# Two transformer layers on eight cores: the loads, sums and engine work of the kernel's front reordered

### What is the reference?

```python
def _L0_attn_ref(data, weight, mask):
    block_mask = mask.reshape(nb, 32, kb, 32).astype(jnp.float32).sum(axis=(1, 3)) > 0
    elem_mask = jnp.repeat(jnp.repeat(block_mask, 32, axis=0), 32, axis=1)
    return jnp.einsum('bsk,nk->bsn', data, weight * elem_mask)
...
x = L0_attn_data
x = x + _layernorm(_L0_attn_ref(_layernorm(x), weight, mask))
x = x + _layernorm(_L0_ffn_ref(_layernorm(x), w_gate, b_gate, w_up, b_up, w_down, b_down))
x = x + _layernorm(_L1_attn_ref(_layernorm(x), Wqkv, bqkv, Wo, bo))
x = x + _layernorm(_L1_ffn_ref(_layernorm(x), w_gate, w_up, w_down))
```

### What does the change do?

The four mask chunks are loaded ahead of the four weight chunks, and the mask's row sums are spread and compared in two pairs instead of four chunks. `block_ones` is no longer loaded: GpSimd writes it with memsets. The identity is loaded by ScalarE's queue. The FFN biases are loaded after the first two FFN weight blocks, the attention biases after the first six. ScalarE centres all four tiles (VectorE computes only the negated mean), and normalises all four tiles for the FFN (VectorE did tile 1). TensorE takes the mixing's high part of a chunk ahead of the low part of the chunk before it. The idle-keeping matmuls are re-spread: 12 in each of four places instead of 8 in two, and 10 more before tile 0 of the FFN is transposed. Hunks that only rename semaphores are left out.

```diff
...
 QSCALE = 128.0
 ATT_SCALE = 1.0 / float(P) ** 0.5
 
-WARM_UP, WARM_START, WARM_PROB, WARM_NORMS, WARM_FFN1 = 40, 8, 8, 42, 4
+WARM_UP, WARM_START, WARM_IN1, WARM_PROB, WARM_NORMS, WARM_FFN1 = 40, 12, 10, 8, 42, 4
 
 NS = 8
 NR = 4
...
          + [("att", 0), ("in3", 0), ("ffn1", 0)])
 NORM = {norm: e for e, norm in enumerate(NORMS)}
 
-SCALED = [("in0", 2), ("in1", 0), ("in1", 2), ("in1", 3), ("in2", 0), ("in2", 1), ("in2", 2)]
+SCALED = [*(("in0", t) for t in range(TT)), *(("in1", t) for t in range(TT)), ("in2", 0), ("in2", 1), ("in2", 2)]
 
 
 T_IN0, T_IN1, T_IN2, T_IN3 = 0, TT, 2 * TT, 3 * TT
...
 
         @block.sync
         def _(sp):
-            def load_mix(k):
-                sp.dma_start(maskb[:, k], mask[:, k]).then_inc(mask_loaded[k], 16)
-                sp.dma_start(stage[:, k], w_mix[:, k]).then_inc(mix_loaded[k], 16)
-
             def load_gu(g):
                 r, _ = raw_place(g)
                 if g < 2:
...
                 load_gu(g)
                 load_d(g)
 
-            sp.dma_start(x[:, 0], x_in[0]).then_inc(x_loaded[0], 16)
-            sp.dma_start(x[:, 1], x_in[1]).then_inc(x_loaded[1], 16)
-            sp.dma_start(ident[:], identity).then_inc(ident_loaded, 16)
-            sp.dma_start(ones_blk[:], block_ones).then_inc(ones_loaded, 16)
+            def load_x(t):
+                sp.dma_start(x[:, t], x_in[t]).then_inc(x_loaded[t], 16)
+
+            load_x(0)
+            load_x(1)
             for k in range(KC):
-                load_mix(k)
-            sp.dma_start(x[:, 2], x_in[2]).then_inc(x_loaded[2], 16)
-            sp.dma_start(x[:, 3], x_in[3]).then_inc(x_loaded[3], 16)
-            for dst, src in ((bg, b_gate), (bu, b_up), (bqk, b_qk), (bv, b_v), (bo, b_o)):
-                sp.dma_start(dst[:], src).then_inc(bias_loaded, 16)
-            for g in range(ATT_AT):
+                sp.dma_start(maskb[:, k], mask[:, k]).then_inc(mask_loaded[k], 16)
+            for k in range(KC):
+                sp.dma_start(stage[:, k], w_mix[:, k]).then_inc(mix_loaded[k], 16)
+            load_x(2)
+            load_x(3)
+            load_ffn(0)
+            load_ffn(1)
+            sp.dma_start(bg[:], b_gate).then_inc(bias_loaded, 16)
+            sp.dma_start(bu[:], b_up).then_inc(bias_loaded, 16)
+            for g in range(2, ATT_AT):
                 load_ffn(g)
+            for dst, src in ((bqk, b_qk), (bv, b_v), (bo, b_o)):
+                sp.dma_start(dst[:], src).then_inc(att_bias_loaded, 16)
             wait_gu_split(sp, ATT_AT - 4)
             wait_gu_split(sp, ATT_AT - 3)
             sp.dma_start(attw[:, 0:3 * KC * P], w_qkv).then_inc(attw_loaded, 16)
...
 
             def mask_chunk(k):
 
-                pool.wait_ge(keep_ready, k + 1)
+                pool.wait_ge(keep_ready, k // 2 + 1)
                 pool.wait_ge(mix_loaded[k], 16)
                 G.tensor_tensor(masked_w[:, k].rearrange("p (b c) -> p b c", c=BLK),
                                 stage[:, k].rearrange("p (b c) -> p b c", c=BLK),
...
 
             G.memset(idle[:], 0.0).then_inc(zeros_set, 1)
             G.memset(minus_half[:], -0.5).then_inc(half_set, 1)
+            G.memset(ones_blk[:], 0.0).then_inc(ones_set, 1)
             pool.wait_ge(half_set, 1)
+            pool.wait_ge(ones_set, 1)
+            for b in range(P // BLK):
+                G.memset(ones_blk[b * BLK:(b + 1) * BLK, b * BLK:(b + 1) * BLK], 1.0).then_inc(ones_set, 1)
             for k in range(KC):
                 mask_chunk(k)
             root("mix", 0)
...
                 S.activation(y[:, t], x[:, t], ACT.Identity, bias=neg_mr[:, e:e + 1],
                              scale=1.0 if name == "in0" else rstd[:, e:e + 1]).then_inc(y_ready, 1)
 
+            S.dma_start(ident[:], identity).then_inc(ident_loaded, 16)
             act.wait_ge(half_set, 1)
             S.activation(act_scratch[:], minus_half[:], ACT.Silu)
             act.wait_ge(ident_loaded, 16)
...
                 act.wait_ge(masked, k + 1)
                 S.copy(chunk(wide_hi, k), masked_w[:, k]).then_inc(mix_hi_ready, 1)
 
+            norm_in("in0", 0, T_IN0)
+            norm_in("in0", 1, T_IN0)
             xT_high(T_IN0, 0, ring[:, 0])
             xT_high(T_IN0, 1, ring[:, 1])
             for k in range(KC):
                 mix_high(k)
             norm_in("in0", 2, T_IN0)
+            norm_in("in0", 3, T_IN0)
             xT_high(T_IN0, 2, ring[:, 2])
             xT_high(T_IN0, 3, ring[:, 3])
-            split_high(0)
-            split_high(1)
+            gu_high(0)
+            gu_high(1)
             norm_in("in1", 0, T_IN1)
+            d_high(0)
             xT_high(T_IN1, 0, acc[:, 0])
+            norm_in("in1", 1, T_IN1)
+            d_high(1)
             xT_high(T_IN1, 1, acc[:, 1])
-            act.wait_ge(bias_loaded, 16 * 5)
+            act.wait_ge(bias_loaded, 32)
             silu(0)
             split_high(2)
             g_high(0)
...
             act.wait_ge(y_ready, T_IN1 + 1)
             e = NORM["mix", 0]
             S.activation(x[:, 0], x[:, 0], ACT.Identity, bias=neg_mr[:, e:e + 1]).then_inc(x_shifted, 1)
+            act.wait_ge(att_bias_loaded, 48)
             S.copy(oT_hi[:], bv[:].broadcast_to([P, P])).then_inc(bv_hi_ready, 1)
             for u in range(SKEW, LAST_A + 2):
                 gate(u)
...
                 V.tensor_scalar(y[:, t], x[:, t], mv[:, e, 0:1], rstd[:, e:e + 1],
                                 ALU.subtract, ALU.mult).then_inc(y_ready, 1)
 
-            def centred(t):
-
-                e = NORM["in0", t]
-                dve.wait_ge(aggr_done, e + 1)
-                if t > 0:
-                    dve.wait_ge(y_ready, T_IN0 + t)
-                V.tensor_scalar(y[:, t], x[:, t], mv[:, e, 0:1], None, ALU.subtract).then_inc(y_ready, 1)
-
             def centre_shift(t):
 
                 e = NORM["in0", t]
...
                 V.reduce_sum(blk_rows[:, k], maskb[:, k].rearrange("p (b c) -> p b c", c=BLK),
                              AX).then_inc(blk_summed, 1)
 
-            def keep_blocks(k):
-
-                dve.wait_ge(blk_spread, k + 1)
-                V.tensor_scalar(keep[:, k], acc[:, k, 0:D // BLK], 0.0, None, ALU.is_gt).then_inc(keep_ready, 1)
+            def keep_blocks(h):
+
+                dve.wait_ge(blk_spread, h + 1)
+                V.tensor_scalar(keep[:, 2 * h:2 * h + 2], acc[:, 2 + h, 0:2 * D // BLK].rearrange("p (k b) -> p k b", k=2),
+                                0.0, None, ALU.is_gt).then_inc(keep_ready, 1)
 
             def mix_low(k):
                 dve.wait_ge(mix_hi_ready, k + 1)
...
 
 
 
-            dve.wait_ge(x_loaded[0], 16)
-            norm("in0", 0, x[:, 0])
-            centred(0)
-            dve.wait_ge(x_loaded[1], 16)
-            norm("in0", 1, x[:, 1], meanwhile=lambda: sum_blocks(0))
-            centred(1)
+            def centre(t):
+
+                dve.wait_ge(x_loaded[t], 16)
+                norm("in0", t, x[:, t])
+                centre_shift(t)
+
+            centre(0)
+            centre(1)
+            for h in range(2):
+                for k in range(*HALVES[h]):
+                    sum_blocks(k)
             keep_blocks(0)
-            sum_blocks(1)
             xT_low(T_IN0, 0, ring[:, 0])
             keep_blocks(1)
             xT_low(T_IN0, 1, ring[:, 1])
-            sum_blocks(2)
             mix_low(0)
-            keep_blocks(2)
-            sum_blocks(3)
             mix_low(1)
-            keep_blocks(3)
-            dve.wait_ge(x_loaded[2], 16)
-            norm("in0", 2, x[:, 2], meanwhile=lambda: mix_low(2))
-            dve.wait_ge(x_loaded[3], 16)
-            norm("in0", 3, x[:, 3], meanwhile=lambda: centre_shift(2))
+            centre(2)
+            mix_low(2)
+            centre(3)
             mix_low(3)
-            centred(3)
+            dve.wait_ge(aggr_done, TT)
             e = NORM["in0", 0]
             V.tensor_scalar(eps_mix[:], mv[:, e:e + TT, 1], EPS, EPS, ALU.add, ALU.mult).then_inc(eps_mix_ready, 1)
 
...
             dve.wait_ge(x_updated, 2)
             norm("in1", 1, x[:, 1])
             xT_low(T_IN0, 2, ring[:, 2])
-            norm_in("in1", 1, T_IN1)
+            in_shift("in1", 1)
             xT_low(T_IN0, 3, ring[:, 3])
             xT_low(T_IN1, 0, acc[:, 0])
             own_shift("mix")
...
             result_norm("mix", A_MIX, 2)
             result_norm("mix", A_MIX, 3)
             residual("mix", 2, acc[:, 2])
-            dve.wait_ge(bias_loaded, 16 * 5)
+            dve.wait_ge(bias_loaded, 32)
             product(0)
             dve.wait_ge(x_updated, 3)
             norm("in1", 2, x[:, 2], meanwhile=lambda: product_low(0))
...
             xT_low(T_IN1, 3, acc[:, 3])
             down_low(2)
             up_down_low(3)
+            dve.wait_ge(att_bias_loaded, 48)
             dve.wait_ge(bv_hi_ready, 1)
             V.tensor_tensor(oT_lo[:], bv[:].broadcast_to([P, P]), f32(oT_hi[:]), ALU.subtract).then_inc(bv_lo_ready, 1)
```

(39 more changed lines are left out.)

### Where does the old version spend its time?

One profiled execution on the slowest core, in us unless ns is written; L12 is line 12 of the kernel. 1 busy time (PEld: TensorE's weight loads), 2 busy tenths in 40 slices (PEclk: granted clock), 3 DMA queues, 4 the chain that ended last, 5 costly groups with the idle time before them and its releaser, 6 DMA issues.

```text
span 179.8 us, 2768 instructions; the slowest of 8 cores (176.6 to 179.8 us)
## 1 busy us (share of the span) xinstructions
PE 158.4 (88%) x957; PEld 135.8 (76%) x957; DVE 128.7 (72%) x263; ACT 87.6 (49%) x160; POOL 60.1 (33%) x61
## 2 busy tenths in 40 slices
PE   7159797999999999999999999999999999997620
PEld 7047675899999888888888999998798878765410
DVE  1346899985977547397795567297998878887663
ACT  3112376256755743459354425123767965644520
POOL 0023339782343659155271235122314520000001
PEclk9755999999999999999999999999999999999985
DMA  6898899332065502989948531100000512000001
GB/s 142 86 230 239 216 284 332 110 149 62 0 233 180 175 0 15 317 262 403 317 113 320 184 119 48 69 2 2 4 0 0 174 65 58 0 0 0 4 0 60
DMA packets 9663, 22.36 MB, mean 124 GB/s; under 512 B 1584, under 2 KB 2096, under 8 KB 9648
## 3 DMA queue, kind: packets, MB, share of 16 engines
q1 hardware_dynamic: 9648, 22.17, 40.5%
HBM read 21.90 MB, written 0.26 MB: 123 GB/s over the span
## 4 chain that ended last, share of the span: by engine, by line
PE 59%; issue 16%; DVE 10%; SPq 5%; DMA 5%; ACT 1%; POOL 1%; POOLq 0%; DVEq 0%
PE ring L1157 12%; PE ring L1154 12%; PE ring L1153 12%; PE acc L1145 5%; PE acc L1146 5%; PE acc L1147 5%; DMA x<-x_in_dram 5%; DVE stats L742 3%; SPq L352 3%; PE acc L1164 2%; SPq L353 1%; ACT y L573 1%; DVE y L757 1%; PE acc L1157 1%; DVE mv L745 1%
## 5 line engine op out<-in xcount | busy, mean ns | idle before, releaser
L423 POOL TENSOR_TENSOR wgu_lo<-raw_gu,wgu_hi 128x512 fp32r<-128x512 f32 x18 | 28.8, 1604 | 35.9 <-ACT wgu_hi L523 35.9
L1154 PE MATMUL ring<-xT_hi,wgu_lo 128*128 128x256 f32 (+1 forms) x120 | 35.6, 318 | 0.0
L1153 PE MATMUL ring<-xT_hi,wgu_hi 128*128 128x256 f32 (+1 forms) x120 | 35.5, 318 | 0.0
L417 POOL TENSOR_TENSOR rstd<-var_eps,minus_half 128x1 f32<-128x1 f32 x19 | 11.0, 579 | 54.7 <-DVE var_eps L1129 27.6
L1153 PEld LDWEIGHTS ring<-xT_hi,wgu_hi 128*128 128x128 f32 x120 | 22.8, 190 | 2.0
L1154 PEld LDWEIGHTS ring<-xT_hi,wgu_lo 128*128 128x128 f32 x120 | 22.8, 190 | 1.9
L1157 PE MATMUL ring<-xT_lo,wgu_hi 128*128 128x256 f32 (+1 forms) x120 | 23.5, 318 | 0.0
L820 DVE TENSOR_TENSOR wgu_lo<-raw_gu,wgu_hi 128x512 fp32r<-128x512 f32 x18 | 17.9, 992 | 7.7 <-ACT wgu_hi L523 7.7
L523 ACT CAST wgu_hi<-raw_gu 128x1024 fp32r<-128x1024 f32 x21 | 22.0, 1049 | 2.7 <-DMA raw_gu<-ffn_gu_dram 2.7
L551 ACT CAST g_hi<-prod 128x256 fp32r<-128x256 f32 (+2 forms) x17 | 8.0, 471 | 30.1 <-DVE prod L903 30.1
L840 DVE TENSOR_TENSOR wd_lo<-raw_d,wd_hi 128x512 fp32r<-128x512 f32 x16 | 20.7, 1301 | 0.0
(11 more groups left out here) (206 smaller groups left out, 332.6 us busy)
## 6 DMA issues: line engine op xcount, KB each, us to landing
raw_gu<-ffn_gu_dram SPq DMA_DIRECT2D x22, 512.0 KB, 4.7
raw_d<-ffn_d_dram SPq DMA_DIRECT2D x22, 256.0 KB, 4.9
x<-x_in_dram SPq DMA_DIRECT2D x4, 256.0 KB, 6.4
raw_gu<-mask_dram SPq DMA_DIRECT2D x4, 256.0 KB, 9.0
raw_gu<-w_mix_dram SPq DMA_DIRECT2D x4, 256.0 KB, 9.2
raw_gu<-w_qkv_dram SPq DMA_DIRECT2D x1, 768.0 KB, 4.3
bo<-b_o_dram SPq DMA_DIRECT2D x1, 256.0 KB, 4.2
raw_gu<-w_o_dram SPq DMA_DIRECT2D x1, 256.0 KB, 4.7
```

Of the source, the lines that this page charges most:

```text
L417: G.tensor_tensor(rstd[:, e:e + 1], var_eps[:, e:e + 1], minus_half[:], ALU.pow).then_inc(rstd_ready, 1)
L423: G.tensor_tensor(lo[:, 0].rearrange("p k m -> p (k m)"), raw_gu[:, r, 0:KC * P], f32(hi[:, 0].rearrange("p k m -> p (k m)")), ALU.subtrac ...
L1153: nc.tensor.matmul(dst, w[0], m[0], start=start and q == 0, stop=False)
L1154: nc.tensor.matmul(dst, w[late], m[1 - late], start=False, stop=False)
```

### How fast was the old version?

| | |
|---|---|
| time, median of 3 runs | 181.33 us (179.86 to 183.03) |
| the profiled execution | 181.68 us; span of its slowest core 179.8 us, of all cores 176.6 to 179.8 us |
| mean granted TensorE clock, by core | 0.951 to 0.983 of full speed |
| busy share: PE, DVE, ACT, POOL | 88%, 72%, 49%, 33% |
| granted clock in the first seven of 40 slices (4.5 us each), in tenths | 9 7 5 5 9 9 9 |
| chain of waits, by engine | PE 59%, issue 16%, DVE 10%, sync queue 5%, DMA 5% |

### What was expected?

The front was taken as bound by loads, through the third token tile's transfer, not by TensorE. Terms 0.65 + 0.2 + 0.7, about 1.6 us, turn 181.3 into 179.7 us, range 176.8 to 181.8.

### Did it help?

The kernel now needs 0.76% less time.

The changed kernel takes 180.03 us (median of 20 runs, 178.7 to 181.83) beside 181.54 us for the kernel before (20 runs): a ratio of 0.9924, 95% interval 0.9903 to 0.9946, so 1.4 us less by the ratio (1.0 to 1.8 us) and 1.5 us by the medians. The profiled execution took 179.3 us, its slowest core 177.4 us.

The account below looks back on a forecast made before the run.

Parts of the forecast that it names:

- Small loads: In the front's loads: no longer loading block_ones, 64 KB at 98 GB/s, gains 0.65 us.
- way to 177 us: First mask chunk's 4.02 us wait is owed to small-row loads ahead of it; 177 us; over 2% faster had chance 0.14.
- Tile 1 to ScalarE: At the FFN's entry: normalising tile 1 takes 1.52 us on VectorE, 0.81 us on ScalarE; gains 0.7 us.
- Centring off VectorE: Tile 3's centring leaves VectorE, saving 0.49 us, 0.2 us counted: statistics have no other work between dependent steps.
- the chain of waits of the slowest core: In the front: loads bound it, through the third token tile's transfer, 10.77 us ending at 20.00 us, not TensorE.
- The mask order: Mixing: masks first move no bytes ahead of the token tiles; first product later, last little earlier; no gain counted.
- The idle matmuls: The ten added idle matmuls fall into a gap; no time counted for them.
- way to 183 us: Mixing starts about 1.6 us later; at a low clock TensorE ends it about 3 us late, giving 183 us.
- Late biases: The biases loaded late should land before they are needed; no time counted for them.

Follow-up runs that it names:

- second profile of the changed kernel: The unmodified changed kernel run and profiled again beside the follow-up runs on one chip; ratio 0.9919 to the kernel before, mean core span 176.89 ± 0.06 us.

### Why was the prediction right, and where it was not?

The forecast was 1.6 us less, and 1.4 us less was measured (ratio 0.9924, 0.9903 to 0.9946). The main cause is that the front got rid of two pieces of work that stood in its path, and their prices were not far from those forecast: 0.54 ± 0.17 us for the small loads and 0.49 us for the normalising of tile 1. Together they are 1.03 us of the 1.28 ± 0.09 us that the mean core span (the mean of the span over the eight cores and the runs) fell when all was measured on one chip. The mask order in pairs with its idle matmuls (matmuls on zeros that only keep TensorE busy) adds 0.15 ± 0.16 us, not distinguishable from zero, as measured on another chip. The total was met by a sum whose account of the limit was wrong, as told below, so part of the agreement is luck.

**Small loads, forecast 0.65 us.** The prediction counted `block_ones` alone, 64 KB at the 98 GB/s that the slowest core had from 5 to 10 us. With `block_ones` written by memsets and the identity issued from ScalarE's queue, and nothing else changed, the mean core span of the kernel before fell by 0.54 ± 0.17 us (the ratio of the times, 0.9963, has an interval of 0.9918 to 1.0007 that just reaches 1). Put back into the changed kernel, the two loads cost 1.14 ± 0.12 us, about 0.2 of it perhaps behind the front. The first mixing matmul then started 0.7 us later in the mean of the cores (15.02 and 14.33 us, one profile each). The step held in size, but by luck in part: the runs price the two loads together, the other seven cores had 146 to 275 GB/s in that stretch, at which 64 KB would be 0.2 to 0.4 us (an estimate from these rates), and the third token tile, through which the gain was to come, was not what most cores waited for. Nor is it shown through which transfer the gain came. The price also hangs on the kernel around it: with the loads put back, 4.3 of eight cores per run had a mean granted clock under 0.97 instead of 3.0.

The forecast's way to 177 us was that the wait for the first mask chunk, 4.02 us, was owed to these loads. The profiles do not bear this out. On the eight cores of the kernel before it was 0.63 to 4.02 us, and it stayed: with only the two loads changed it was 0.52 to 3.50 us, and in the changed kernel on one chip up to 3.87 us. Putting the loads back did not make the first mask sum later (7.94 us in the mean of the cores, 8.24 us without them).

**Tile 1 to ScalarE, forecast 0.7 us.** The stretch from the first statistics of a mixing result to the first FFN gate matmul went from 9.77 to 9.28 us on every core, and back to 9.77 us with the normalising alone put back: 0.49 us. The mechanism was right and the term too large. The 0.7 us compared the two instructions only (1.52 and 0.81 us). ScalarE's instruction started later: on the slowest cores of the two main profiles VectorE's stood 6.57 us behind those statistics (30.37 less 23.80) and ScalarE's 6.99 us behind them (28.76 less 21.77). It needs a negated shift from VectorE, ready at 28.56 us, and it stands behind ScalarE's own cast of tile 0, which began at 28.27 us and takes 0.59 us. Of these 0.4 us about 0.2 came back, because VectorE had the low parts of tile 3 ready sooner.

VectorE's 1.5 us for this instruction were mostly a wait. With the normalising put back it ran from 27.68 to 29.18 us while GpSimd's subtraction ran from 27.61 to 28.90 us; in the kernel before the same instruction took 0.55 us at 130.4 us, where GpSimd was not at work, and 1.50 us at 28.5 us, beside GpSimd. The Trainium skill, page "SBUF — State Buffer", section "SBUF: two separate sides", says that GpSimd and VectorE share a port pair, and that of a GpSimd instruction and a VectorE one in a two-port mode or with two SBUF inputs, whichever starts first holds the pair for its whole length while the other blocks. The trace agrees that VectorE's, begun second, ended only after GpSimd's; it ended 0.28 us after it and not the full 0.55 us, which is not explained here.

**Centring off VectorE, forecast 0.2 us.** It was not tried alone. The measured parts (0.54, 0.49, 0.15) leave 0.1 us of the 1.28 us, inside the error, for it and all else. The traces show about that size: from the start of the last chunk's low part to the first statistics of a mixing result it is 1.45 or 1.46 us where VectorE centres tile 3 and TensorE keeps up, and 1.27 or 1.28 us where ScalarE does it, with the old order of TensorE's matmuls too. The reason given, statistics with no other work between their steps, was not it: from the third tile's statistics to that low part VectorE took 2.56 us before and 2.61 us after (core 0).

**What sets the end of the mixing.** The prediction read the chain of waits of the slowest core, which hangs on the third token tile's transfer, and took it for the kernel's limit. This step failed. Even on that core VectorE was idle for the tile for 0.17 us only, and one other core waited for it, 1.00 us. On cores 0 to 5 VectorE came to that tile 1.74 to 1.77 us after the fourth mask sum began, tied to that sum and not to the tile's landing: the chunk loop of sum, spread, compare, multiply and cast set its pace. On two of these six, cores 2 and 3, VectorE then waited 1.94 and 0.87 us more for TensorE, which ran from 15 to 20 us at a granted clock of 0.50 and 0.66.

**The mask order, forecast as worth nothing.** The sum was near (0.27 us more without the idle matmuls, 0.15 us less with them), the reason was not right. The prediction said that the first product comes later (it did, 13.81 us instead of 12.75 us in the mean) and the last little earlier. In fact the mixing became shorter by 2.2 us, from 8.87 to 6.67 us up to the first statistics, in the whole change. But that needs TensorE at full clock: with the masks first and in pairs and nothing else changed, 5.3 of eight cores per run had a mean granted clock under 0.97, and the mean core span rose by 0.27 ± 0.12 us. Where TensorE's clock was low only at the start, the chunk loop had been hiding it. From the kernel before, the busy time by stretch on three cores (the last three numbers are granted clock, DMA share and GB/s):

```profile
core 2: us, PE busy (x) PEld busy (x) DVE busy (x) ACT busy (x) POOL busy (x), PEclk, DMA share, GB/s
10.00:15.00 5.00, 4.71 (x26) 4.06 (x25) 3.45 (x8) 1.72 (x3) 1.42 (x2) 0.50 0.99 244
15.00:20.00 5.00, 5.00 (x13) 3.64 (x13) 4.88 (x11) 1.96 (x3) 2.09 (x2) 0.50 0.83 277
...
core 4: us, PE busy (x) PEld busy (x) DVE busy (x) ACT busy (x) POOL busy (x), PEclk, DMA share, GB/s
10.00:15.00 5.00, 4.62 (x26) 3.54 (x24) 2.88 (x7) 1.72 (x3) 1.71 (x3) 1.00 0.97 275
15.00:20.00 5.00, 5.00 (x22) 3.51 (x21) 4.88 (x12) 1.96 (x3) 1.73 (x2) 1.00 0.91 319
...
core 5: us, PE busy (x) PEld busy (x) DVE busy (x) ACT busy (x) POOL busy (x), PEclk, DMA share, GB/s
10.00:15.00 5.00, 5.00 (x29) 4.46 (x28) 3.37 (x8) 1.72 (x3) 2.10 (x2) 0.50 0.91 275
15.00:20.00 5.00, 4.99 (x21) 3.52 (x20) 4.65 (x11) 1.52 (x3) 2.10 (x2) 0.88 0.65 182
```

Core 5, at half clock until past 15 us, took 8.20 us from its first mixing matmul to the first statistics, and core 4, at full clock throughout, 8.43 us: the low clock cost core 5 nothing. Core 2, at half clock to 20 us, took 10.04 us, so there it cost already. In the changed kernel VectorE waits for TensorE at that point on all eight cores, and the stretch takes 5.9 to 6.1 us at full clock and up to 8.0 us below it.

**The idle matmuls, forecast to fall into a gap.** The ten added ones cost nothing, as said: with and without them it is 9.28 us from the first statistics to the first FFN gate matmul. But idle matmuls also pay, which the prediction left out. With all of them thinned to the number of before, the changed kernel had 5.6 cores per run with a mean granted clock under 0.97 instead of 3.0, and took 0.53 ± 0.10 us more mean core span. The Trainium skill, page "TensorE: Matmul & The Clock Gate", section "What's actually happening", says that the array's clock is gated to 1.2 GHz when idle and that activity releases it; the runs agree, with fewer cores at a low mean clock where there are more idle matmuls, and the trace shows the two levels, with matmuls of 512 columns every 0.43 us at one and every 0.23 us at the other (core 3 in the second profile of the changed kernel, start us and length us):

```profile
16.21 0.63 PE L1200 MATMUL acc<-wide_hi,xT_hi 128*128 128x512 f32 x1
16.64 0.63 PE L1200 MATMUL acc<-wide_hi,xT_lo 128*128 128x512 f32 x1
...
20.42 0.40 PE L1200 MATMUL acc<-wide_hi,xT_hi 128*128 128x512 f32 x1
20.65 0.39 PE L1200 MATMUL acc<-wide_hi,xT_lo 128*128 128x512 f32 x1
```

This also answers the forecast's way to 183 us, in which the clock stays low through the mixing: it did fall on some cores, and on two of them the first statistics came at 21.5 and 21.8 us instead of the 19.5 to 20.1 us of the four whose mixing ran at full clock, but cores with a mean clock under 0.97 were 3.0 per run where they had been 6.4.

**Late biases.** They should land in time, and did: from the first FFN gate matmul to the end both kernels take 146.4 us.

**Behind no part of the gain** is TensorE's new order: with each low part taken right behind its high part the changed kernel had 176.78 ± 0.07 us mean core span, with its own order 176.89 ± 0.06 us.

### What carries over to other kernels?

Where eight cores run the same program, read the chain on several of them before naming the limit, and read how long the engine was idle for what the chain names: the transfer that filled 9.23 us of the slowest core's chain was waited for on two cores of eight, and on that core for 0.17 us. When a reordering turns a loop of waits into a dense run of matmuls, see at which clock that run will go; here idle matmuls ahead of it were worth 0.5 us, and the reordering without them cost 0.3 us. And take small constants off the queue that feeds the first work: 128 KB of them, one half dropped and the other on a second queue, were worth 0.54 ± 0.17 us here.

### What did the hardware show that was not expected?

- The clock's low stretch comes at a different time on each core of one execution. In the profile of the kernel before, the granted clock from 10 to 15 us was 0.50 on five cores, 0.77 on one and 1.00 on two; from 15 to 20 us it was 0.50 on one core and 0.66 to 1.00 on the others. Of the changed kernel's ten runs on one chip, cores with a mean clock under 0.97 took 177.84 us and the others 176.33 us, and the slowest core, which is the metric, was a low one in nine. So part of the spread of the times goes with which cores are low, and that differs from run to run.
- The last store of 96 KB took 1.8 us from issue to landing in the changed kernel and 2.9 us in the one that differed from it only in which engine normalises tile 1, 145 us earlier. On all eight cores of that profile it took 2.6 to 3.2 us. The cause stays open; it would have made a 0.5 us effect look like 1.4 us, had the trace not been cut at the first FFN matmul.
